# Zeroing the slot buffers by copies during attention, a reordered tail, and semaphores cleared by range

**Trace summary.** The page is one execution under the profiler, slowest core; times in us unless marked ns, Lnnn a source line. Parts: engine busy times, 40 slices in busy tenths (PEclk is TensorE's granted clock), DMA queues, the critical chain, the costliest instruction groups (busy, mean ns, idle before and its releaser), DMA issues. The chain is left out here.

```text
span 3032.4 us, 57352 instructions
## 1 busy us (share of the span) xinstructions
PE 2701.1 (89%) x13656; PEld 2244.8 (74%) x13656; DVE 1930.6 (64%) x4383; ACT 1719.7 (57%) x4016; POOL 1940.6 (64%) x1739
## 2 busy tenths in 40 slices
PE   5899999999998699999999999697874999879984
PEld 4687778878876378787787788586763888768873
DVE  4777777777783677777777776253633455664465
ACT  2577777777776277787777778432211443224442
POOL 2598889888897289888888889521340322463224
PEclk9799999999999699999999999898986999879997
DMA  3001101010011101010010010334432443224453
GB/s 67 10 23 26 25 19 25 22 22 22 19 26 24 36 17 22 23 25 19 22 29 22 19 22 21 105 126 136 139 127 88 148 144 101 77 101 132 154 163 120
DMA packets 165645, 186.93 MB, mean 62 GB/s; under 512 B 56941, under 2 KB 130931, under 8 KB 165369
## 3 DMA queue, kind: packets, MB, share of 16 engines
q1 hardware_dynamic: 152056, 150.17, 17.0%
q0 software_dynamic: 12288, 33.57, 3.4%
q10 hardware_dynamic: 1024, 0.26, 0.0%
HBM read 100.56 MB, written 78.64 MB: 59 GB/s over the span
## 5 line engine op out<-in xcount | busy, mean ns | idle before, releaser
L363 POOL TENSOR_TENSOR pl<-pr,ph 128x512 fp32r<-128x512 f32 (+3 forms) x1184 | 1374.1, 1185 | 199.5 <-ACT ph L612 169.0
L609 ACT ACTIVATE pr<-ps 128x512 f32<-128x512 f32 (+3 forms) x1280 | 692.6, 541 | 429.5 <-DVE ps L737 185.5
L786 DVE TENSOR_REDUCE part<-ps 128x1 f32<-128x512 f32 (+3 forms) x1152 | 705.4, 618 | 143.3 <-PE ps L446 123.6
L612 ACT ACTIVATE ph<-ps 128x512 fp32r<-128x512 f32 (+3 forms) x1280 | 692.8, 542 | 0.0
L446 PE MATMUL ps<-k_hi,q_parts 128*128 128x512 f32 (+3 forms) x1280 | 496.4, 390 | 50.7 <-DVE part L786 26.2
L460 PE MATMUL ps<-q_parts,k_hi 128*128 128x512 f32 (+3 forms) x1280 | 487.2, 381 | 0.3
L480 PE MATMUL ps<-ph,v_hi 128*128 128x512 f32 (+3 forms) x1280 | 476.2, 372 | 7.8 <-POOL pl L363 7.8
L461 PE MATMUL ps<-q_row,k_lo 65*128 65x512 f32 (+3 forms) x1280 | 474.2, 370 | 0.0
L481 PE MATMUL ps<-ph,v_lo 128*128 128x512 f32 (+3 forms) x1280 | 469.9, 367 | 0.0
L482 PE MATMUL ps<-pl,v_hi 128*128 128x512 f32 (+3 forms) x1280 | 467.1, 365 | 0.0
L446 PEld LDWEIGHTS ps<-k_hi,q_parts 128*128 128x128 f32 x1280 | 247.2, 193 | 138.7 <-DVE part L786 62.2
(11 more groups left out here) (207 smaller groups left out, 3834.0 us busy)
## 6 DMA issues: line engine op xcount, KB each, us to landing
work<-x_slots SPq DMA_DIRECT2D x148, 128.0 KB, 2.4
e_slots<-work SPq DMA_DIRECT2D x148, 128.0 KB, 1.9
rec<-recip_rows SPq DMA_DIRECT2D x128, 128.0 KB, 3.4
y_latent<-y_sums SPq DMA_DIRECT2D x128, 128.0 KB, 2.9
yg<-y_latent SPq DMA_DIRECT2D x32, 512.0 KB, 5.4
x_slots<-accr SPq DMA_DIRECT2D x8, 1184.0 KB
acc_shared<-accw SPq DMA_DIRECT2D x14, 512.0 KB, 8.6
accr<-acc_shared SPq DMA_DIRECT2D x14, 512.0 KB, 4.6
```

What stands on the lines that cost most here:

```text
L363: eng.tensor_tensor(pl[:, s % RING, 0:w], pr[:, s % RING, 0:w], f32(ph[:, s % RING, 0:w]), ALU.subtract).then_inc(sem, 1)
L609: act.activation(pr[:, s % RING, 0:w], src, ACT.Exp).then_inc(S["probs"], 1)
L612: act.activation(ph[:, s % RING, 0:w], src, ACT.Exp).then_inc(S["probs_hi"], 1)
L786: ins = dve.tensor_reduce(dst, src[:, 0:w], AX.X, ALU.max)
```

**Starting point.**

| what | before |
|---|---|
| time, median of 3 runs (lowest, highest) | 3055.87 us (3052.61, 3056.48) |
| profiled execution: its time, its span | 3034.35 us, 3032.4 us |
| busy PE, DVE, ACT, POOL | 89%, 64%, 57%, 64% |
| mean TensorE clock granted | 0.941 |
| first load of the mixture's tokens issued | 1943.6 us |
| last issue of a DMA load of an expert tile | 2930.0 us |
| fills of `x_slots`: count, size, first and last issue | 8, 1184 KB, 2023.7 and 2293.9 us |
| stores of `acc_shared`: count, median to landing, longest | 14, 4.6 us, 34.5 us |
| first tile's load issued | 2316.2 us |

**Task.**

```python
x = x + attn(layernorm(x))                  # q, latent -> k, v; causal softmax; Wout
xf = layernorm(x)                           # 4096 tokens of 256
for j in range(2):
    gate = xf @ router_W[j] + router_b[j]
    ids = top_k(gate + gate_bias[j], 2)
    weights = softmax(where(chosen, gate, -inf))
    h = xf @ exp_Wup + exp_bup              # for each expert
    h = silu(h @ exp_Wg + exp_bg) * h
    combined = sum(weights * (h @ exp_Wdown + exp_bdown))
    s = xf @ share_Wup + share_bup          # shared expert, 2 parts
    s = silu(s @ share_Wg + share_bg) * s
    y = xf + combined + (s @ share_Wdown + share_bdown).sum(parts)
    xf = rmsnorm(y) * norm_w[j]
x = x + xf
```

**Patch.** Three things. The zeros: the weight stage writes one tile of zeros to memory (`zero_rows`); in the first turn of each attention pass 32 copies of 303 KB, memory to memory, fill both slot buffers (so they are filled twice), and the eight fills of the mixture go. The tail: blocks 12 to 15 are summed in place in `xcur` (loaded ahead), blocks 14 and 15 have banks of their own for the shared expert, whose sum is added before the gathered rows, and adds are interleaved with the gating. The semaphores: contiguous numbers are cleared with one instruction.

```diff
 def clear_semaphores(nc, sems):
 
-    for s in sems:
-        nc.sync.sem_clear(s)
+    numbers = sorted(s.num for s in sems)
+    first = numbers[0]
+    for n, after in zip(numbers, numbers[1:] + [None]):
+        if after != n + 1:
+            nc.sync.sem_clear(range(first, n + 1))
+            first = after
     nc.all_engine_barrier()
...
+        zero = sb("zero", [P, ZERO])
...
+                sp.wait_ge(S["zero_set"], 1)
+                sp.dma_start(zero_rows, zero[:, :]).then_inc(S["zero_stored"], DMA)
+                sp.wait_ge(S["zero_stored"], DMA)
...
+                pool.memset(zero[:, :], 0.0).then_inc(S["zero_set"], 1)
...
+                def clear_slots(part):
+
+                    for b in range(B):
+                        rows = x_slots[b].rearrange("r d -> (r d)").rearrange("(a p n) -> a p n", p=P, n=ZERO)
+                        for a in (2 * part, 2 * part + 1):
+                            sp.dma_start(rows[a], zero_rows).then_inc(S["cleared"], DMA)
+
                 def turn(p, more, first=False):
                     for half in range(2):
                         for qb in range(QB):
                             divide(p, half, qb)
+                            if first:
+                                clear_slots(QB * half + qb)
                             if half or qb:
                                 store(p, half - (qb == 0), (qb - 1) % QB)
...
+                sp.wait_ge(S["cleared"], DMA * B * SLOTS * D // (P * ZERO))
...
+ZERO = SLOTS * D // (16 * P)
...
+        xt_late = yy[:, :, 0:DT, :]
+
+        def acc_rows(r):
+
+            return accr[:, r % 2] if r < 12 else xcur[:, (r - 12) // 2, 2 + r % 2]
+
+        def x1_rows(r):
+
+            return x1t[:, r % 2] if r < 14 else xcur[:, 0, r % 2]
...
+        def down_bank(r):
+
+            return T_BANK if r == LATE[1] else DOWN_BANK
...
                 def load_x1(r):
-                    sp.wait_ge(S[f"stored{r % 2}"], DMA * TPB * ((r - 10) // 2 + 1))
+                    sp.wait_ge(S["out_ready"], TPB * (r - 9))
                     sp.dma_start(x1t[:, r % 2], x1_dram[r - 8]).then_inc(S[f"x1_in{r % 2}"], DMA)
+
+                def load_kept():
+
+                    sp.wait_ge(S["acc"], 2 * 12)
+                    for k in range(2):
+                        sp.dma_start(xcur[:, 0, k], x1_dram[6 + k]).then_inc(S[f"x1_kept{k}"], DMA)
+                        sp.dma_start(xcur[:, 0, 2 + k], acc_dram[12 + k]).then_inc(S[f"acc_kept{k}"], DMA)
 
                 def store_out(r):
                     for j in range(TPB):
                         sp.wait_ge(S["out_ready"], TPB * (r - 8) + j + 1)
-                        sp.dma_start(out_v[r - 8][:, j, :], accr[:, r % 2, j, :]).then_inc(S[f"stored{r % 2}"], DMA)
+                        sp.dma_start(out_v[r - 8][:, j, :], acc_rows(r)[:, j, :]).then_inc(S[f"stored{r % 2}"], DMA)
...
-                    if r == 0:
-                        sp.wait_ge(S["zeroed"], 1)
-                    sp.dma_start(x_slots[r // QB].rearrange("(a p k) d -> a p k d", a=QB, k=16)[r % QB],
-                                 F["zero"][0:SLOTS // 64, None, :].broadcast_to([SLOTS // 64, 16, D])).then_inc(S[f"cleared{r // QB}"], DMA)
                     if r:
                         store_acc(r - 1)
...
+                            if c and k == 10:
+                                load_kept()
...
                 tiles(1)
-                load_acc(12)
-                load_acc(13)
+                load_x1(12)
+                load_x1(13)
                 store_out(12)
-                load_x1(14)
                 store_out(13)
-                load_x1(15)
                 store_out(14)
                 store_out(15)
...
                 turn(14, 16)
-                shared_up(14, range(3))
                 turn(15, 17)
-                shared_up(14, (3,))
+                shared_up(14, range(4))
                 shared_up(15, (0, 1))
                 shared_down(14)
                 shared_up(15, (2, 3))
...
-                    if n == 0 and g < 2:
-                        pool.wait_ge(S[f"cleared{g}"], 4 * DMA)
...
                     if r in LATE:
-                        dve.wait_ge(S["add_b"], TPB * (r + 1))
+                        dve.wait_ge(S["turned"], 18)
                     elif r:
                         dve.wait_ge(S["acc_stored"], DMA * r)
                     for k in range(2):
                         dve.wait_ge(S["down"], 2 * r + k + 1)
                         js = slice(2 * k, 2 * k + 2)
                         if r in LATE:
-                            two = accr[:, r % 2, js, :]
-                            dve.tensor_tensor(two, ps[:, DOWN_BANK + k, :].rearrange("p (j d) -> p j d", d=D), two, ALU.add).then_inc(S["acc"], 1)
+                            two = acc_rows(r)[:, js, :]
+                            dve.tensor_tensor(two, ps[:, down_bank(r) + k, :].rearrange("p (j d) -> p j d", d=D), two, ALU.add).then_inc(S["acc"], 1)
...
-                    last = u // TPB in LATE
-                    if last and u % 4 == 0:
-                        dve.wait_ge(S[f"stored{u // 4 % 2}"], DMA * TPB * (u // 8 - 4))
-                    elif u % 4 == 0:
-                        dve.wait_ge(S[f"acc_in{u // 4 % 2}"], DMA * (u // 8 + 1))
-                    base = xcur[:, 1, j // TPB, j % TPB, :] if last else row
+                    r = u // TPB
+                    row = acc_rows(r)[:, u % TPB, :]
+                    if r in LATE:
+                        dve.wait_ge(S["acc"], 2 * r + u % TPB // 2 + 1)
+                    elif r >= 12 and u % TPB == 0:
+                        dve.wait_ge(S[f"acc_kept{r % 2}"], DMA)
+                    elif u % TPB == 0:
+                        dve.wait_ge(S[f"acc_in{r % 2}"], DMA * (r // 2 + 1))
                     if g == 3:
                         dve.wait_ge(S[f"late{j}"], 2 * DMA)
                     else:
                         dve.wait_ge(S[f"gathered{u % 4}"], 2 * DMA * (u // 4 + 1))
                     got = late[:, j, 0, :] if g == 3 else gath[:, u % 4, 0, :]
-                    dve.scalar_tensor_tensor(out=row, in0=got, scalar=F["mix"][:, g % 2, 0, j:j + 1], in1=base,
+                    dve.scalar_tensor_tensor(out=row, in0=got, scalar=F["mix"][:, g % 2, 0, j:j + 1], in1=row,
                                              op0=ALU.mult, op1=ALU.add).then_inc(S["add_a"], 1)
...
-                    if r:
-                        dve.wait_ge(S["scale"], r)
-                    dve.tensor_scalar(F["rms_var"][:, :], F["sums"][:, r % 2, :], 1.0 / D, RMS_EPS, ALU.mult, ALU.add).then_inc(S["scale_var"], 1)
+                    if r >= 2:
+                        dve.wait_ge(S["scale"], r - 1)
+                    dve.tensor_scalar(F["rms_var"][:, r % 2, :], F["sums"][:, r % 2, :], 1.0 / D, RMS_EPS, ALU.mult, ALU.add).then_inc(S["scale_var"], 1)
...
                 xt_lo(16)
-                for k in range(4):
-                    gated(14, k)
                 xt_lo(17)
+                gated(14, 0)
+                units((48,))
+                gated(14, 1)
+                units((49,))
+                gated(14, 2)
+                units((50,))
+                gated(14, 3)
                 for m in range(2):
                     add_gated(14, m)
                 late_lo(14)
-                units(range(48, 52))
+                units((51, 52))
                 gated(15, 0)
+                units((53,))
                 gated(15, 1)
                 variance(12)
-                units(range(52, 54))
+                units((54,))
                 gated(15, 2)
                 gated(15, 3)
                 for m in range(2):
                     add_gated(15, m)
                 late_lo(15)
-                units(range(54, 56))
+                units((55,))
+                take_shared(14)
                 normalize(12)
                 variance(13)
-                units(range(56, 60))
-                take_shared(14)
+                units((56, 57))
+                take_shared(15)
+                units((58, 59))
                 normalize(13)
                 variance(14)
-                units(range(60, 64))
-                take_shared(15)
+                units((60, 61))
                 normalize(14)
+                units((62, 63))
                 variance(15)
                 normalize(15)
```

More of the change, by code:

```diff
@@ L61, in clear_semaphores, with build_weights @@
 def clear_semaphores(nc, sems):
-    for s in sems:
-        nc.sync.sem_clear(s)
+    numbers = sorted(s.num for s in sems)
[4 more added lines that the diff above has]
+            first = after
     nc.all_engine_barrier()
-def build_weights(nc, T, w):
+def build_weights(nc, T, w, zero_rows):
     with ExitStack() as ctx:
@@ L73, in sb @@
             return ctx.enter_context(nc.sbuf_tensor(name, shape, dt))
-        names = ["qk_loaded", "vo_loaded", "d_loaded", "zeroed", "made", "m_ready", "n_ready", "hi_done", "lo_done"]
```

(89 more changed lines are left out.)

**Effect.** The kernel now needs 2.5% less time.

The changed kernel takes **2977.99 us** (2977.79 to 2982.99, 4 runs) against 3056.18 us: a ratio of 0.975, 95% interval 0.9736 to 0.9764, 78.2 us less. That is 11 us above the forecast of 2967 us.

What follows compares the result with a forecast made beforehand. Transfers held up by the zero fills were taken to bound the first round's blocks, and TensorE once they go. Terms: 3055.9 - 68 - 13 - 16 + 8 = 2967 us, range 2935 to 3000 us.

Steps and rivals of the forecast that it cites:

- The first round's blocks: Mixture's first round: without the fills, transfer waits go and TensorE, 92% busy, bounds the stage; gain 68 us.
- the forecast's own stretch: First round's block stage from 2032 to 2316 us, 284 us, with TensorE busy 199 us; forecast to last 216 us.
- The copies in attention: Both attention passes: GpSimd, TensorE and ScalarE hold the stage, transfers have slack; copies cost 8 us.
- The tail: After the last gather: 18 us to the last add become about 7, some GpSimd waits go; gain 13 us.
- Clearing by range: Semaphore clearing, 9 us at the kernel's end and half as much per attention pass, nearly all goes: gain 16 us.
- The other side: Attention's first turn, both passes: reciprocals' round trips queue behind copies, about 30 us per group; kernel 3219 us; slower 0.04.

**Why the prediction was right, and where its terms were off.**

The main cause of the measured gain is the form of the old zero fill. Each of the eight fills took 1184 KB from 74 partitions of 16 rows, ran at about 50 GB/s with 14% of the transfer engines' time in use, and the stores of the shared sum and the loads of tokens queued behind it landed after 20 to 35 us. With the old fills put back into the changed kernel it took 3038.1 us, and with the same fills taken from 32 partitions of 37 rows 2946.9 us: one division was worth 91 us (88 by the ratios to the kernel before on each chip, 0.9961 and 0.9673), more than the whole change. The prediction had the cost, transfers held up by the fills, but not why a fill was slow; that the copies that took its place were fast, and did not hold up attention as the fills had held up the mixture, was luck as far as its argument goes. The Trainium skill, page "DMA: Bandwidth & Descriptors", section "Why a DMA increments its semaphore by 16 and not by 1", says that a transfer runs on the largest number of engines, at most 16, that divides the slowest dimension of both sides. That makes 2 for 74 and 16 for 32 or 128, and the traces agree: 14% of the engines' time with 74, as of about 2 engines, 89% with 32, and 89 to 98% with the new copies of 128 rows.

- **The first round's blocks, forecast -68 us: right.** The step was that the waits for transfers go and TensorE then bounds the stage at 92% busy. The whole stage fell from 373.9 us, in a second profile of the kernel before (372.6 in the first), to 298.2 us, 75.7 us less. In the forecast's own stretch, from 88 us after the stage's start, 210 us remained where 216 were put, with TensorE busy for 196 us, 93%. The granted clock of the stage rose from 0.86 to 0.93, which the forecast named and left out of its sum. One reading behind it was off: 4.6 us is the median over the loads and the stores of the shared sum together. The fourteen stores alone have 8.6 us, the seven of the first round 30.5 and the seven of the second 2.6, so in the round with the fills a slow store was the rule.
- **The copies in attention, forecast +8 us: mis-sized.** It held that transfers have slack there. Attention with the copies ended 21.6 us later than in the run that had the old fills and no copies, and moving the copies into the mixture brought 18 us (2960.0 against 2978.0 us). The transfers themselves were fast, 3 to 5 us a group. But VectorE's reciprocal waits for a small transfer that lands behind a group: it stood still for 10.1 us in three waits of up to 4.0 us in the first pass's first turn and for 7.7 us in the second's, where the run without copies had 1.0 and 1.1 us, and the waits of TensorE, ScalarE and GpSimd for one another grew in the same turn. If all of it reached the end, that is 17.8 - 2.1 = 15.7 of the 21.6 us. With the copies kept and the old tail put back, these waits were 11.9 us and attention ended 15.8 us later than without copies; in both runs some 6 us were not traced.
- **The tail, forecast -13 us: too large.** The step that failed is that 18 us from the last gather to the last add become about 7, as only the last rows' add, a square, the scale and one normalisation remain. 12.9 us remained, 5.5 us less than before: ahead of the last rows' adds VectorE still normalises the block before, and the adds begin 6.1 us after the last gather's end. The other step, that GpSimd's waits ahead of the gathers go, failed too: the gathers were interrupted for 3.3 us in the profile that the forecast read, for 18.2 us in the second profile of the same kernel, and for 11.3 us after. From the last tile's load to the end these two traces have 117.1 and 100.6 us, of which 6.5 us are the clearing, so about 10 us are the tail's; with the old tail put back alone that part was 9.0 us longer, but the kernel's median only 3.9 us, which is within the noise.
- **Clearing by range, forecast -16 us: mis-sized.** It put 9 us at the end and as much in both attention passes together, of which nearly all was to go. At the end 6.5 us went (12.1 to 5.6 us from the last add to the end), and 4.0 us over both attention passes (the mixture began at 1939.1 us with clearing by range and without copies, and at 1943.1 us before).
- **The other side, 3219 us,** had asked for groups of copies as slow as a fill, about 30 us. They took 3 to 5 us, with 89 to 98% of the engines' time in use.

The terms as these traces have them, -75.7, -1.4 (rest of the mixture), -10.0, -10.5 and +21.6, sum to -76.0 us; the errors of the tail, the clearing and the copies, 22 us together, were partly made up by the larger gain of the blocks, so that the forecast's nearness of 11 us is in part luck.

**What to carry to other kernels.**

A store that lands late may be waiting for the transfer ahead of it in the queue: look at the transfer engines' share while it drains. A share as low as 14% with others waiting points at the form of the transfer, and a division into a multiple of 16 (32 x 37 rows for 74 x 16, worth 91 us here) is tried before the work is moved elsewhere: it is a change of one statement, and beat the changed kernel's 2978.0 us with 2946.9. Work that was moved into a stage with idle transfer engines still delayed the small transfers that VectorE waits for there (10.1 us in one turn, 1.0 without), so their landing is what to look at, not the stage's mean share.

**What the runs showed that was not expected.**

ScalarE stands still for some 10 us ahead of a SiLU of the shared expert in the tail of six of the seven profiles, with no releaser that the profile names. In the changed kernel it was 13.0 us, although the last of the twelve matmuls it waited for is recorded as done at 2911.2 us and it went on at 2926.0. It was 8.9 and 9.5 us with the new copies in the mixture, 7.5 and 10.7 us with the old tail, 13.0 us with the old fills put back, 12.3 us with the fills from 32 partitions, and in the kernel before 11.4 us in one profile and nothing in the other, which was 20 us shorter. Late in the first round's blocks a wait of 12.8 to 16.8 us stands ahead of one such SiLU in all seven profiles (14.6 us in the changed kernel); there the profile names a matmul as the releaser in five of them and no engine in the other two. No experiment here took the stall away, and its cause stays open; it means that a single profile of this kernel can be 15 us off in its tail.
